# Six weight slots fed by six runs of tiles, second-choice rows eight deep, and six batches' second-choice rows scattered in the experts' stage

## The edit

The experts use six weight slots in place of three. The 39 tiles are cut into six runs (three of seven tiles, three of six), one for each slot, and the second pass goes through each run backwards. Three slots are loaded during attend as before; the other three lie in memory that attend's `qvg` and `k_t` held, and are loaded at the start of the experts' stage. The ring of second-choice rows in attend has eight places and is seven batches ahead (before: six and five). The second-choice rows of batches 26 to 31 are no longer scattered in attend: each has a place of its own in the experts' stage, is loaded at its start, and is scattered by GpSimd ahead of steps 0, 3, 6, 9, 12 and 15. The experts' ring of partial results has six places (before: four), and the transposed output has two PSUM tiles (before: one). Some semaphores of prepare are merged, and `spot` shares `steps_up`'s memory.

```diff
-WSLOTS = 3
-SLOT_TILES = LT // WSLOTS
-assert LT % WSLOTS == 0
+WSLOTS, EARLY_SLOTS = 6, 3
+B_LATE = 26
+RUNS = tuple(range(7 * i, 7 * i + 7) for i in range(3)) + tuple(range(21 + 6 * i, 27 + 6 * i) for i in range(3))
+assert LT == 39 and len(RUNS) == WSLOTS
...
-    RX, RB, READY = 4, 6, 2
+    RX, RB, READY = 4, 8, 2
...
-        spot = s.sb("spot", [P, 2, E, NT])
...
+        spot = steps_up
...
-        self.w = s.sb("w", [P, WSLOTS, WM], F32R)
+        early = s.sb("w", [P, EARLY_SLOTS, WM], F32R)
+        self.w = [early[:, i, :] for i in range(EARLY_SLOTS)]
...
+    def add_late(self, s):
+        late = s.sb("w_late", [P, WSLOTS - EARLY_SLOTS, WM], F32R)
+        self.w = self.w + [late[:, i, :] for i in range(WSLOTS - EARLY_SLOTS)]
...
-        e = eng.value_load(self.k.tile_expert[:, i, 1:2], min_val=0, max_val=E - 1)
+        e = eng.value_load(self.k.tile_expert[:, 0, RUNS[i][0]:RUNS[i][0] + 1], min_val=0, max_val=E - 1)
...
-    RX, RA, RB, LEAD = ahead.RX, 5, ahead.RB, 5
+    RX, RA, RB, LEAD = ahead.RX, 5, ahead.RB, 7
...
-                if b.n > 0 and b.plus(LEAD).exists:
+                if 0 < b.n < B_LATE - LEAD:
...
-                if 21 <= b.n < 21 + 2 * WSLOTS:
+                if 21 <= b.n < 21 + 2 * EARLY_SLOTS:
...
-                scatter_b(b)
+                if b.n < B_LATE:
+                    scatter_b(b)
...
-    RING, PR, YT, YR, WR = 10, 4, 6, 8, WSLOTS
+    RING, PR, YT, YR = 10, 6, 6, 8
+    RL = B - B_LATE
+    PASSES = [[(i, run[m]) for m in range(len(RUNS[0])) for i, run in enumerate(RUNS) if m < len(run)],
+              [(i, RUNS[i][-1 - m]) for m in range(len(RUNS[0])) for i in (3, 4, 5, 0, 1, 2) if m < len(RUNS[i])]]
+    STEPS = PASSES[0] + PASSES[1]
...
+        late_b = s.sb("late_b", [P, RL, TC, BW])
...
+        slots.add_late(s)
...
-        ps_r = s.ps("ps_r", [P, 2, D])
+        ps_r = [s.ps(f"ps_r{i}", [P, 2, D]) for i in range(2)]
...
-            return j % WR * SLOT_TILES + j % LT // WR
+            return STEPS[j][1]
+
+        def slot_of(j):
+
+            return STEPS[j][0]
+
+        def visits(j):
+
+            return [m for m in range(j) if slot_of(m) == slot_of(j)]
+
+        def filled(j):
+
+            return 16 * (len(visits(j)) + 1)
...
+        def late_at(j):
+
+            return [n for n in range(B - B_LATE) if 3 * n == j]
...
+            def load_late(n):
+                sp.dma_start(late_b[:, n, :, 0:D], xn_d[:, B_LATE + n, :, :]).then_inc(late_loaded[n // 2], 16)
...
-                i, at = j % WR, j // WR
-                e = sp.value_load(k.tile_expert[:, i, at + 1:at + 2], min_val=0, max_val=E - 1)
-                before = sp.value_load(k.tile_expert[:, i, at:at + 1], min_val=-1, max_val=E - 1)
-                sp.wait_ge(upped, 2 * (j - WR + 1))
+                i, last = slot_of(j), visits(j)[-1]
+                e, before = expert_of(j), expert_of(last)
+                sp.wait_ge(upped, 2 * (last + 1))
                 with sp.If(e != before):
                     slots.load_up(sp, i, e)
                 with sp.Else():
                     sp.sem_inc(w1_loaded[i], 16)
-                sp.wait_ge(y_made, j - WR + 1)
+                sp.wait_ge(y_made, last + 1)
                 with sp.If(e != before):
                     slots.load_down(sp, i, e)
                 with sp.Else():
                     sp.sem_inc(w2_loaded[i], 16)
 
-            load_rows(0)
+            for j in range(EARLY_SLOTS):
+                load_rows(j)
+            for i in range(EARLY_SLOTS, WSLOTS):
+                for part in range(2):
+                    slots.load_first(sp, i, part)
+                load_rows(i)
+                for n in range(2 * (i - EARLY_SLOTS), 2 * (i - EARLY_SLOTS) + 2):
+                    load_late(n)
             for j in range(N + 1):
-                if j + 1 < N:
+                if j + 1 == LT:
+                    sp.wait_ge(late_sent, 16 * TC * RL)
+                if WSLOTS <= j + 1 < N:
                     load_rows(j + 1)
-                if WR <= j < N:
+                if WSLOTS <= j < N:
...
+            def late_rows(n):
+                at = (B_LATE + n) * TC
+                g.wait_ge(late_loaded[n // 2], 32)
+                g.tensor_copy(late_b[:, n, :, D:BW], k.meta[:, at:at + TC, 1, :]).then_inc(late_meta, 1)
+                g.wait_ge(late_meta, n + 1)
+                for c in range(TC):
+                    g.indirect_dma_start(out=k.rows_b_dram[:, :], in_=late_b[:, n, c, :], in_offset=None,
+                                         out_offset=bass.IndirectOffsetOnAxis(ap=k.place[:, at + c, 1:2], axis=0)
+                                         ).then_inc(late_sent, 16)
+
             for j in range(N):
+                for n in late_at(j):
+                    late_rows(n)
...
-                if j >= 1:
-                    pe.wait_ge(y_copied, j)
+                if j >= 2:
+                    pe.wait_ge(y_copied, j - 1)
                 for h_ in range(2):
-                    last = pe.transpose(ps_r[:, h_, :], y_t[:, j % YT, h_ * P:(h_ + 1) * P], k.ident[:, :])
+                    last = pe.transpose(ps_r[j % 2][:, h_, :], y_t[:, j % YT, h_ * P:(h_ + 1) * P], k.ident[:, :])
...
+    def add_heads(self, s):
+        self.qvg = s.sb("qvg", [P, NT, KEEP])
+        self.k_t = s.sb("k_t", [P, B * T])
```

More of the change, by code:

```diff
@@ L160, in prepare @@
         loaded, consts, chain_v, chain_g = s.sem("loaded"), s.sem("consts"), s.sem("chain_v"), s.sem("chain_g")
-        cn_ready, cscale_ready, cproj_ready = s.sem("cn_ready"), s.sem("cscale_ready"), s.sem("cproj_ready")
-        tposed, t_copied, products, parts_ready, parts_moved = (s.sem(n) for n in (
-            "tposed", "t_copied", "products", "parts_ready", "parts_moved"))
+        cent_links, cscale_ready = s.sem("cent_links"), s.sem("cscale_ready")
+        turned_then_products, copied_then_parts, parts_moved = (s.sem(n) for n in (
+            "turned_then_products", "copied_then_parts", "parts_moved"))
         block = stack.enter_context(nc.Block(no_gpsimd_drain=True))
@@ L185, in _ @@
             sp.wait_ge(loaded, 16 * len(loads))
-            sp.wait_ge(parts_ready, 1)
+            sp.wait_ge(copied_then_parts, 2)
             for j in range(3):
@@ L233, in _ @@
                             head_mask[:, 2:4, :, :].rearrange("p g j r -> p g (j r)"), ALU.add).then_inc(consts, 1)
-            g.wait_ge(cn_ready, 1)
+            g.wait_ge(cent_links, 1)
             g.tensor_tensor(cn[:, 2:3], cn[:, 1:2], mhalf[0:E, :], ALU.pow).then_inc(cscale_ready, 1)
@@ L242, in _ @@
             chain(v.tensor_reduce(cn[:, 0:1], cent_sq[:, :], AX.X, ALU.add))
-            v.tensor_scalar(cn[:, 1:2], cn[:, 0:1], EPS * EPS, None, ALU.max).then_inc(cn_ready, 1)
+            v.tensor_scalar(cn[:, 1:2], cn[:, 0:1], EPS * EPS, None, ALU.max).then_inc(cent_links, 1)
             v.wait_ge(cscale_ready, 1)
             chain(v.tensor_scalar(cn[:, 3:4], cn[:, 2:3], MAX_NORM, 1.0, ALU.mult, ALU.min))
-            v.tensor_scalar(cent_sq[:, :], cent[:, :], cn[:, 3:4], None, ALU.mult).then_inc(cproj_ready, 1)
-            v.wait_ge(tposed, 1)
+            v.tensor_scalar(cent_sq[:, :], cent[:, :], cn[:, 3:4], None, ALU.mult).then_inc(cent_links, 1)
+            v.wait_ge(turned_then_products, 1)
             v.tensor_copy(wp_t[:, :], ps_wt[:, :])
@@ L252, in _ @@
             chain(v.tensor_copy(c_t[:, :], ps_ct[:, :]))
-            v.tensor_tensor(c_tsq[:, :], c_t[:, :], c_t[:, :], ALU.mult).then_inc(t_copied, 1)
-            v.wait_ge(products, 1)
+            v.tensor_tensor(c_tsq[:, :], c_t[:, :], c_t[:, :], ALU.mult).then_inc(copied_then_parts, 1)
+            v.wait_ge(turned_then_products, 2)
             v.tensor_copy(k.w_proj[:, G0:X0], ps_m[:, 0, :])
@@ L261, in _ @@
             chain(v.tensor_tensor(rest[:, :], rest[:, :], parts[:, 1, :], ALU.subtract))
-            v.tensor_copy(parts[:, 2, :], rest[:, :]).then_inc(parts_ready, 1)
+            v.tensor_copy(parts[:, 2, :], rest[:, :]).then_inc(copied_then_parts, 1)
             v.wait_ge(consts, 1)
@@ L270, in _ @@
             pe.wait_ge(loaded, 16 * len(loads))
-            pe.wait_ge(cproj_ready, 1)
+            pe.wait_ge(cent_links, 2)
             pe.transpose(ps_wt[:, :], k.w_proj[:, X0:NP], k.ident[:, :])
             pe.transpose(ps_b[:, :], bias_rows[:, :], k.ident[0:NB1 + 2, 0:NB1 + 2])
-            pe.transpose(ps_ct[:, :], cent_sq[:, :], k.ident[0:E, 0:E]).then_inc(tposed, 1)
-            pe.wait_ge(t_copied, 1)
+            pe.transpose(ps_ct[:, :], cent_sq[:, :], k.ident[0:E, 0:E]).then_inc(turned_then_products, 1)
+            pe.wait_ge(copied_then_parts, 1)
             pe.matmul(ps_m[:, 0, :], wp_t[:, :], c_t[:, :], start=True, stop=True)
             pe.matmul(ps_m[:, 1, :], ones_f[:, :], c_tsq[:, :], start=True, stop=True)
-            pe.matmul(ps_m[0:1, 2, :], k.b_cols[:, 1:2], c_t[:, :], start=True, stop=True).then_inc(products, 1)
```

(74 more changed lines are left out.)

## What the kernel has to compute

```python
# x: 32 x 256 x 128; 16 heads of 8; top_k: 27 queries of each head; E = 8 experts, F = 512
xn = layernorm(x)
# attention: only the 27 queries of each head with the largest |q| attend (causal); the other rows are zero
_, index = top_k(sum(abs(q)), 27)
out_a = scatter(softmax(q[index] @ k.T * scale) @ v, index) @ Wo + bo
# experts: two nearest centroids in hyperbolic distance, weights by softmax of the two
top_v, top_i = top_k(-arccosh(arg), 2)
comb = sum(one_hot(top_i) * softmax(top_v))
h = gelu(xn @ W1[e] + b1[e])                 # for each expert e
out_b = sum_e comb[e] * (h @ W2[e] + b2[e])
return x + out_a + out_b
```

## Baseline

| | |
|---|---|
| median of 3 runs | 624.55 us (624.4 to 629.32) |
| profiled execution | 625.58 us, span 623.9 us |
| PE, PEld busy | 532.5 us (85%), 417.7 us (67%) |
| DVE, ACT busy | 470.9 us (75%), 445.0 us (71%) |
| POOL busy | 401.2 us (64%) |
| mean granted TensorE clock | 0.949 |
| attend's scatters | 64 of second-choice and 64 of first-choice rows, 64.9 and 63.5 us busy |

### Its profile

How to read it: one execution, slowest core, us unless ns; L and a number is a source line. 1 busy time by engine, 2 the same in 40 slices (tenths; PEclk the granted TensorE clock), 3 DMA queues, 4 the chain that set the end, 5 groups by cost and what they waited for, 6 DMA issues and landing times. The chain is left out here.

```text
span 623.9 us, 15936 instructions
## 1 busy us (share of the span) xinstructions
PE 532.5 (85%) x4770; PEld 417.7 (67%) x4770; DVE 470.9 (75%) x1516; ACT 445.0 (71%) x1198; POOL 401.2 (64%) x442
## 2 busy tenths in 40 slices
PE   1499999822799999999973999999999997989993
PEld 0245444301467666665642999999998997989993
DVE  3344577888489987996752789988898897987894
ACT  0489989701488887787762778878887976777882
POOL 4356858683767777777761266766676475766666
PEclk9999999955799999999995999999999999999998
DMA  1497768989968777879943273375538355554551
GB/s 56 121 275 241 228 196 270 322 295 387 275 169 203 205 212 212 224 192 281 282 131 117 70 247 115 116 228 191 188 106 262 88 176 183 176 164 129 177 176 30
DMA packets 109938, 120.35 MB, mean 193 GB/s; under 512 B 13085, under 2 KB 90080, under 8 KB 109850
## 3 DMA queue, kind: packets, MB, share of 16 engines
q1 hardware_dynamic: 93706, 86.94, 49.0%
q0 software_dynamic: 10112, 21.14, 9.5%
q10 hardware_dynamic: 6032, 11.24, 4.9%
HBM read 68.02 MB, written 53.07 MB: 194 GB/s over the span
## 5 line engine op out<-in xcount | busy, mean ns | idle before, releaser
L1593 ACT ACTIVATE experts_h<-experts_ps_h,slots_w 128x256 f32<-128x256 f32 x312 | 129.3, 465 | 59.5 <-PE experts_ps_h L1534 37.9
L1514 POOL DMA_INDIRECT partial_scratch<-experts_y_rows,experts_dest x78 | 89.0, 1141 | 65.3 <-DVE experts_y_rows L1639 39.2
L1510 POOL DMA_INDIRECT out<-experts_y_rows,experts_dest x78 | 87.8, 1125 | 48.7 <-issue 25.0
L1618 DVE TENSOR_TENSOR experts_h_lo<-experts_h,experts_h_hi 128x512 fp32r<-128x512 f32 x156 | 101.2, 684 | 5.4 <-ACT experts_h_hi L1598 5.1
L1598 ACT ACTIVATE experts_h_hi<-experts_h 128x512 fp32r<-128x512 f32 x156 | 98.6, 632 | 4.9
L1532 PE MATMUL experts_ps_h<-experts_x_hi,slots_w 128*128 128x256 f32 x312 | 95.3, 305 | 6.1 <-DVE experts_x_lo L1609 3.9
L1532 PE MATMUL experts_ps_y<-experts_h_hi,slots_w 128*128 128x256 f32 x312 | 94.9, 304 | 1.7 <-DVE experts_h_lo L1618 1.6
L1534 PE MATMUL experts_ps_h<-experts_x_hi,slots_w 128*128 128x256 f32 x312 | 89.0, 285 | 0.0
L1533 PE MATMUL experts_ps_h<-experts_x_lo,slots_w 128*128 128x256 f32 x312 | 88.7, 284 | 0.0
L1534 PE MATMUL experts_ps_y<-experts_h_hi,slots_w 128*128 128x256 f32 x312 | 87.9, 282 | 0.0
L1533 PE MATMUL experts_ps_y<-experts_h_lo,slots_w 128*128 128x256 f32 x312 | 87.7, 281 | 0.0
(11 more groups left out here) (216 smaller groups left out, 1271.7 us busy)
## 6 DMA issues: line engine op xcount, KB each, us to landing
experts_rows<-rows_a_scratch SPq DMA_DIRECT2D x39, 258.0 KB, 2.8
slots_w<-w_scratch SPq DMA_DIRECT2D x18, 516.0 KB, 5.2
slots_w<-w_scratch SPq DMA_DIRECT2D x18, 512.0 KB, 4.4
rows_a_scratch<-kept_unused_a ACTq DMA_DIRECT2D x7, 1290.0 KB, 16.0
w_scratch<-project_w_split SPq DMA_DIRECT2D x16, 512.0 KB, 4.3
ahead_idx_row<-idx_scratch SPq DMA_DIRECT2D x32, 216.0 KB
experts_rows<-rows_b_scratch SPq DMA_DIRECT2D x39, 130.0 KB, 2.3
experts_partial<-partial_scratch SPq DMA_DIRECT2D x39, 128.0 KB, 2.2
```

The lines of the kernel that those rows point to most:

```text
L1510: g.indirect_dma_start(out=out_d, out_offset=bass.IndirectOffsetOnAxis(ap=dest[:, r, h_:h_ + 1], axis=0), in_=y_rows[:, r, h_, :], in_offs ...
L1514: g.indirect_dma_start(out=k.partial_dram[:, :], out_offset=bass.IndirectOffsetOnAxis(ap=dest[:, r, h_:h_ + 1], axis=0), in_=y_rows[:, r, ...
L1593: last = act.activation(h[:, i, c, :], ps_h[i][:, c, :], ACT.Gelu, bias=bias[:, n, c:c + 1])
L1618: v.tensor_tensor(h_lo[:, i, part, :], h[:, i, part, :], h_hi[:, i, part, :].bitcast(F32), ALU.subtract).then_inc(h_made, 1)
```

## On the chip

Run time went down by 2.7%.

The changed kernel takes 610.07 us (median of 10 runs, 609.62 to 613.04), the kernel before in the same comparison 628.69 us (10 runs, 624.34 to 630.88). The ratio is 0.9728, with a 95% interval of 0.9700 to 0.9757. The profiled execution took 611.65 us, 14 us less than the profiled one of before (625.58 us).

A forecast was written before the change was run, and what follows sets the result against it. The prediction took TensorE to bound the experts' stage and GpSimd to pace attend. From 624.5 us it took off 11 us for the experts and 5 us for attend, giving 608.5 us; it predicted 608 us, between 598 and 618.

The forecast's parts named there:

- a loss of 17 us: Experts' stage, 348.40 to 606.77 us: 258.4 us for 74 tiles where 74 x 3.26 would be 241.2; about 17 us lost.
- late weights: Experts' stage: with three slots ScalarE waits 14 times, 19.9 us in all; six slots give reloads some 10 us more.
- 11 us: Experts' stage: the part of the 17 us lost that the prediction takes as gained.
- drops of the clock: Experts' stage: counted among the losses that stay after the change; no separate size given.
- the loss at the change of passes: Experts' stage: partial results must have been scattered first; this loss was said to stay, with no separate size.
- the term that was off: Attend: 12 of 128 scatters taken away, 15 us of GpSimd; 5 us taken as gained.
- GpSimd's pace: Attend: GpSimd starts 16 scatters, four batches' work, in 20 us whatever the others do, 1.25 us each.
- the 4.4 us a batch: Attend after batch 25: TensorE and VectorE pace the rest at an estimated 4.4 us a batch.
- sent first-choice rows: Attend: SyncE's queue stands 52.7 us for them, which holds back later loads.
- the longer lead: Attend: the lead of seven puts each first-choice scatter four scatters (5 us) later.
- The way to a slower kernel: Start burst and 12 scatters delay rows and results 15 us, lead costs 8 us, half the weight waits go: about 638 us.
- the free time: Experts' first pass: GpSimd has free time there, into which the 12 scatters go; no size given.

## Looking back

### Why the prediction was right in its time, and where its parts were off

The kernel became 2.7% faster (ratio 0.9728, 610.07 us), and the main cause is the experts' stage. Its weights are now reloaded up to six steps ahead in place of three: with that alone put back, the changed kernel took 629.93 us, 0.9971 of the kernel before. The second cause is the second PSUM tile for the transposed output: with it alone put back the changed kernel took 618.08 us (0.9788 of the kernel before), and put alone into the kernel before it gave 0.9913 of its time, about 5.5 us.

1. The experts' stage. The prediction read a loss of 17 us over 74 tiles at 3.26 us each, called most of it late weights, and took 11 us as gained. The stage gained 12.4 us on those 74 tiles (258.4 to 246.0 us), so the size was right.
2. What the gain is made of was mis-sized. The prediction gave the 11 us to the six slots and no term to the second PSUM tile, and it counted drops of the clock among what stays. In the traces 3.3 us (the tile added to the kernel before) to 5.6 us (the tile taken from the changed kernel) of the 12.4 us belong to the PSUM tile, which leaves 7 to 9 us to the slots. So it was luck that the whole came out: the slots gave less than forecast, and a cause that was not counted made up for it. The trace of before had that cause: in two steps of the second pass two tiles are turned out, TensorE waited 2.24 us in each for VectorE's copy, and behind the second wait its granted clock fell to 0.51. Those two steps and the one behind the second took 16.7 us where three undisturbed ones take 9.8 us. The changed kernel has neither the waits nor the drop.
3. The slots count for more once the order is changed. With late reloads the new order of tiles (with six partial places and the late rows) is dearer than the old one over the 74 tiles, by 6.9 us with one PSUM tile (265.3 against 258.4 us) and by 7.0 us with two (262.1 against 255.1 us). Early reloads take back 13.7 us there with one PSUM tile (265.3 to 251.6 us) and 16.1 us with two (262.1 to 246.0 us). ScalarE's waits for weights are alike in the two orders (24.0 us in 15 waits in the old, 22.7 us in 12 in the new, both with two PSUM tiles); why the fewer and longer ones are dearer was not isolated.
4. The prediction said that the loss at the change of passes, where partial results must have been scattered, stays. In the kernel before that wait cost nothing: SyncE's queue, which stood 16.4 us for its reloads between 455 and 520 us, issued the first load of partial rows at 487.77 us with no wait for scatters, and VectorE used the rows at 491.46 us without waiting. Now the queue comes to that load earlier and stands 9.1 us until the first pass's scatters are sent. The reloads behind it come late, ScalarE waits 3.5 us for them in two waits, and a step takes 5.22 us. This loss is new, and it is the largest one left. The kernel before had a step of 5.07 us too, in the middle of its second pass; there ScalarE waited 2.01 us for weights and VectorE 1.20 us for partial rows.
5. Attend was the term that was off: 5 us predicted, 2.2 us in the first pair of traces, and nothing that more traces bear out. The experts' first rows are loaded at 333.4 and 334.3 us in two traces with the attend of before, and at 331.2, 332.5, 334.1, 335.2 and 335.6 us in five with the changed one, 333.8 and 333.7 us in the mean. From the first to the last batch's rows, which leaves out what differs before attend, the means are 153.8 and 152.4 us, with the five spread from 150.5 to 154.7 us. Two pieces of the working hold: GpSimd's pace (a scatter in 1.26 us), and the 4.4 us a batch once the second-choice rows are out, since in the first trace of the changed kernel the last eight batches took 4.46 us each. The step that failed is that nothing else was counted between the two. In that trace the batch before these eight took 6.80 us, because VectorE waited 2.71 us for its index rows, which SyncE's queue loads; that wait was 5.3, 2.8, 3.2 and 0.6 us in the other four. The queue still stood 51.6 us for sent first-choice rows, where it had stood 52.7 us; the prediction named this and gave it no price behind the change. Whether it, or the load on the DMA engines, delays the index rows was not isolated. The last nine batches also started 1.7 us later in the first trace (VectorE's rows, 283.12 against 281.43 us); that the longer lead causes this, as the prediction had it, is argued. Scattering all rows in attend again with the lead of seven gave 617.98 us and a first load at 338.0 us, so the 12 scatters less seem to be worth about 4 us. A lead of five took 612.89 us, no different from the lead of seven, and its one trace had a later first load (337.2 us), not an earlier one. So it is not shown that the longer lead takes anything back, and how the parts of attend divide stays open.
6. The way to a slower kernel did not come about. The three late slots, rows and late rows at the stage's start held nothing up that can be seen: between its 4th and its 40th tile the changed kernel has no step over 3.31 us, with ten of the 12 scatters among them. GpSimd worked through these and the first pass's scatters with no gap over 0.31 us between 360 and 430 us, so the free time that the prediction gave it was used up there, without holding TensorE up. The first three steps took 12.8 us where they had taken 12.1 us; in the other traces they take 10.5 to 12.5 us, with the clock's rise in them.

Predicted were 16 us; the medians of 10 runs moved by 18.6 us, and the ratio says 17. That 608 us lies so near to 610.07 us is in part luck: the prediction started from 624.55 us, the median of three runs, and the ten runs of the comparison have 628.69 us, so that a start 4.1 us too low and a gain 2.6 us too small nearly cancelled. The two profiled executions differ by 14 us: 12.4 us are the 74 tiles and 2.2 us attend, less 0.6 us in the stage's first tiles. The rest lies in executions that were not profiled. A likely place is the stalls' own spread: in the five kernels or repeats whose reloads start early the runs (4 to 10 each) lie within 0.8 to 4.5 us of each other, in the four whose reloads start late (10 or more each) within 6.5 to 8.2 us. Fewer runs also spread less, so the fairest pair is 3.4 us in 10 runs of the changed kernel against 6.5 us in 10 of the kernel before. That the late reloads cause the spread is argued from this, not shown by a trace.

### What to carry to other kernels

When a buffer is reloaded in the shadow of the work that follows, count the work between the moment it comes free and the moment it is wanted: three slots left an estimated 3.8 us (the landing of 5.2 us less the mean stall, 19.9 us in 14 waits) and nearly every reload stalled, where a distance of six tiles of 3.28 us left none waiting but behind the change of passes. Look for the steps of a pipeline in which two items leave at once: with a single output buffer TensorE stood 2.24 us in each for VectorE's copy, and the idle time can cost a second time as clock. When an engine is relieved of work, find the pace of the next one before the saving is booked.

### What was not expected of the hardware

An idle time of TensorE of 2.24 us ahead of a transpose was followed by half clock in one place of the kernel before (0.51 between 561 and 564 us) and of the kernel with one PSUM tile put back (0.60 between 522 and 524 us), and by no drop in the other place of either trace. With the late reloads put back as well both places were followed by it (0.50 between 532 and 534 and between 566 and 568 us). So the price of one and the same wait was 2.6 us or over 4 us.

A load of weights of 512 or 516 KB took 4.4 or 5.2 us in the median before; after, it took 5.0 or 6.0 us into the three early slots and 4.2 or 5.1 us into the three late ones. In the repeat of the changed kernel the early slots had 4.4 and 5.6 us, so the change itself made no difference that holds. The Trainium skill, "DMA: Bandwidth & Descriptors", "Anatomy of one DMA", gives 2.0 us and the bytes over 436 GB/s for a DMA that GpSimd issues, which is an estimate of 3.2 us for 512 KB. These loads are issued by SyncE's queue, so the figure is only a neighbour; the traces show 1.0 to 2.8 us more, and the measured times are the ones to plan with.
